# A wait for all issued gathers, once in every eight, on the engine that issues them

### What does this kernel compute?

```
deg = max(segment_sum(1, dst, 6250), 1)
xn = layernorm(x)
agg = segment_sum(xn[src], dst, 6250)                  # 100000 gathered rows
x = x + xn @ W1.T + b1 + (agg / deg) @ W2.T + b2       # graph layer
      + linear_attention(xn; qkv_weight, proj_weight) + proj_bias
x = x + mixture(layernorm(x))      # 8 experts, 2 chosen once for all rows from a pooled row
```

### What was edited?

POOL's loop over the 784 gathers is unrolled when the program is built. Before each gather whose number is a multiple of eight, except the first, POOL now also waits until `arrived` has reached the number of groups issued so far. The size of the ring, the releases and the gathers stay as they were.

```diff
@@ -41,6 +41,7 @@
 XI = 6
 NS = 3
 SKEW = 0
+PACE = 8
 OFF = 3
 LEAD = 6
 G4 = 4
@@ -498,6 +499,8 @@
             for b in range(COLS):
                 if b % U == 0:
                     pool.wait_ge(s["released"], b // U + 1)
+                if b % PACE == 0 and b:
+                    pool.wait_ge(s["arrived"], b // U)
                 fetch(b % R, src_col[:, b:b + 1])
             with pool.If(passes > 1):
                 with pool.Fori(1, passes) as a:
```

### What did one profiled run look like?

One profiled execution on the slowest core, in us unless ns is written; L12 is line 12 of the kernel. 1 busy time (PEld: TensorE's weight loads), 2 busy tenths in 40 slices (PEclk: granted clock), 3 DMA queues, 4 the chain that ended last, 5 costly groups with the idle time before them and its releaser, 6 DMA issues.

```text
span 1986.4 us, 31172 instructions
## 1 busy us (share of the span) xinstructions
PE 1661.3 (84%) x8557; PEld 790.7 (40%) x8558; DVE 1055.8 (53%) x2199; ACT 643.2 (32%) x980; POOL 840.6 (42%) x867
## 2 busy tenths in 40 slices
PE   5999899688887878778888877887777887599997
PEld 3554345333343434333343333343333433244443
DVE  8666122455454555444555445554445555467667
ACT  6787332022121222212222212222122222355554
POOL 2344400555556565556655555555565551000000
PEclk9999899888898988888888888988888888699999
DMA  8533301555556565566655556655666552222332
GB/s 286 165 123 113 98 1 32 148 169 161 175 174 192 174 185 168 164 179 180 184 170 160 167 179 175 180 162 165 179 180 179 167 163 87 101 78 92 106 106 94
DMA packets 113568, 296.02 MB, mean 149 GB/s; under 512 B 18602, under 2 KB 21188, under 8 KB 113260
## 3 DMA queue, kind: packets, MB, share of 16 engines
q0 software_dynamic: 62720, 205.57, 35.8%
q1 hardware_dynamic: 35424, 60.21, 9.0%
q10 hardware_dynamic: 15372, 29.58, 4.2%
HBM read 255.80 MB, written 39.49 MB: 149 GB/s over the span
## 4 chain that ended last, share of the span: by engine, by line
PE 60%; issue 16%; DVE 6%; another core or an unknown queue 4%; ACT 3%; DMA 2%; DVEq 1%; ACTq 0%; SPq 0%
PE bank L522 13%; PE bank L523 13%; PE bank L525 12%; PE bank L582 8%; PE bank L583 7%; DMA work<-in_x 1%; PE bank L677 1%; PE bank L678 1%; PE bank L679 1%; PE bank L772 1%; PE bank L731 1%; PE bank L738 1%; DVE ring L1423 1%; DVE work L1274 0%
## 5 line engine op out<-in xcount | busy, mean ns | idle before, releaser
L495 POOL DMA_INDIRECT ring<-table,src_col x784 | 757.9, 967 | 684.3 <-PE bank L608 352.3
L582 PE MATMUL bank<-ring,onehot 128*128 x830 | 319.7, 385 | 56.4 <-issue 49.1
L583 PE MATMUL bank<-ring,onehot 128*128 x830 | 324.7, 391 | 46.0 <-issue 45.6
L1133 DVE TENSOR_SCALAR dg<-bank 128x1 f32<-128x1 f32 x49 | 7.8, 159 | 440.2 <-PE bank L638 218.0
L522 PE MATMUL bank<-wts,xT 128*128 128x512 f16 x588 | 227.1, 386 | 15.1 <-ACT work L916 11.6
L883 ACT ACTIVATE work<-bank,rd 128x512 f32<-128x512 f32 x49 | 33.7, 688 | 609.0 <-issue 321.6
L523 PE MATMUL bank<-wts,xT 128*128 128x512 f16 x588 | 226.8, 386 | 0.0
L522 PE MATMUL bank<-wts,work 128*128 128x512 f16 x392 | 181.5, 463 | 32.3 <-issue 31.7
L523 PE MATMUL bank<-wts,work 128*128 128x512 f16 x392 | 180.5, 461 | 19.3 <-issue 18.3
L1125 DVE TENSOR_TENSOR onehot<-iota_t,dst_col 128x512 f32 x244 | 169.0, 693 | 47.5 <-DVE iota_t L1119 26.7
L585 PE MATMUL bank<-ones,onehot 128*128 128x1 f16 x830 | 138.5, 167 | 37.5 <-issue 37.0
(11 more groups left out here) (259 smaller groups left out, 2809.3 us busy)
## 6 DMA issues: line engine op xcount, KB each, us to landing
ring<-table,src_col POOLq DMA_INDIRECT x784
x_rows<-work ACTq DMA_DIRECT2D x49, 256.0 KB
work<-in_x ACTq DMA_DIRECT2D x48, 256.0 KB
ring<-x_rows SPq DMA_DIRECT2D x12, 1024.0 KB, 5.3
out_x<-ring SPq DMA_DIRECT2D x12, 1024.0 KB
table<-xT SPq DMA_DIRECT2D x46, 256.0 KB, 2.1
ring<-in_x SPq DMA_DIRECT2D x42, 256.0 KB, 2.8
xT<-in_L_mix_qkv_weight SPq DMA_DIRECT2D x2, 1024.0 KB, 8.5
```

The costliest lines, as they stand in the source:

```text
L495: pool.indirect_dma_start(ring[:, n, :], None, table[:, :], bass.IndirectOffsetOnAxis(ap=ap, axis=0)).then_inc(slot_loaded[n], 16)
L582: mm(ps_agg[:, :], w[:, k, :], rows[:, k, 0:D], start=start, stop=False, skip_group_check=True)
L583: r = mm(ps_agg[:, :], w[:, k, :], rows[:, k, D:2 * D], start=False, stop=stop, skip_group_check=True)
```

### How long did it take before?

| | us |
|---|---|
| median of 3 runs | 1986.02 (1983.63 to 1988.55) |
| the profiled execution | 1988.2, span 1986.4 |
| PE busy | 1661.3 (84%) |
| DVE busy | 1055.8 (53%) |
| POOL busy | 840.6 (42%), of it 757.9 in 784 gathers |
| ACT busy | 643.2 (32%) |
| PE idle before its matmuls of L582, L583, L585, L522, L523, L525, L638, put down to issue | 230.4 (the sum of 49.1, 45.6, 37.0, 33.2, 18.3, 25.9, 21.3) |
| gathers (q0) | 205.57 MB, 35.8% of the 16 DMA engines' span |
| mean granted TensorE clock | 0.906 of full speed |

### What did the forecast say?

TensorE set about 28 us a tile; after the change POOL would bind at 25.3 us, allowing at most 120 us over 48 tiles. Two thirds of that, 80 us, gave 1906 us, range 1830 to 1995.

### Faster or slower?

The kernel needs nearly the same time, 0.21% more.

The changed kernel took 1992.33 us (median of 42 runs), beside 1987.51 us for the kernel before (42 runs). The ratio is 1.0021, with a 95% interval of 1.0012 to 1.003: slower by 0.2%. The forecast was 1906 us. The profiled execution took 1996.66 us, with a span of 1994.9 us.

A forecast was written before the change was run, and what follows sets the result against it.

The forecast's parts named there:

- TensorE paces the kernel before: Aggregation stage: TensorE sets about 28 us a tile, POOL idles about 5.35 us; TensorE's issue waits cost 4.7 us a tile.
- roughly half of that stall: TensorE in aggregation: the mid-burst drain saves 2.3 us of waits and 1.5 us of slow clock, some 3.8 us a tile.
- The cause of that stall: TensorE in aggregation: instruction supply held up while many gathers are in flight; waits total 230 us over the run.
- one of the two waits a tile was put at nothing: POOL's gather loop: one new wait falls on groups long arrived; only the one eight gathers in drains.
- A drain taken as 2.6 us: POOL's mid-burst wait: drains the DMA engines at about the existing pause's 2.6 us, which POOL has idle.
- POOL's loop at 25.3 us a tile: Aggregation after the change: POOL binds at 20.1 + 2.6 + 2.6 = 25.3 us a tile.
- at most 120 us to gain: Aggregation stage: POOL's loop caps the gain at 2.5 us a tile, 120 us over 48 tiles.
- the old pause: POOL's existing 2.58 us pause during its sixteen gathers, counted as 2.6 us in the new loop.
- The rival: Aggregation: stall independent of gathers in flight, last group late by up to 1 us a tile, 2030 us; chance of slower 0.17.

### Why the forecast of a gain was wrong

The main cause of the outcome: the change makes POOL wait twice a tile until all its gathers have landed (a full drain), and only one of the two pays. The one in the middle of POOL's burst of sixteen gathers is worth 4.3%: kept alone it took the kernel to 1904.15 us, from 1988.64 us on the same chip. The second one, at the start of the burst, holds POOL about 4 us where it otherwise paused 1.8 us, some 2 us more a tile on a loop that then sets the pace, and the whole gain is lost: 1992.33 us with both.

**TensorE paces the kernel before, with a stall once a tile while POOL gathers without a break: right.** The forecast had the drain halfway through the burst end roughly half of that stall, and alone it did: issue waits ahead of all but the first matmul of a block went from 181.3 us to 83.5 us, and the mean granted clock from 0.906 to 0.951. With both drains they are 19.1 us, at a clock of 0.925. Asking for all groups but the youngest, which leaves POOL almost unheld (three waits, 8.3 us in all), brought no gain: 1990.65 us, a clock of 0.906, and 227.8 us of issue waits (230.4 us before), those ahead of the first matmul of a block included.

**The cause of that stall, the engine's instruction supply held up by gathers in flight: only in part shown.** What is shown is that full drains shorten it: 181.3 us with none, 83.5 us with one in mid-burst, 19.1 us with two a tile, nothing with four. Halving every gather's bytes hardly changed it (193.4 us of waits against 230.4 us; 1976.31 us against 1988.6 us), so the load in bytes isn't the main cause. Whether it is the number of transfers or packets outstanding, or POOL's own work of issuing them back to back, was not separated, nor was it shown that what TensorE lacks is instructions. The record gives it little support: between 700 and 1600 us, more than 30 tiles, the DMA view has 4 packets in an instruction queue, in the kernel before as in the changed one. The cause of the stall stays open.

**The step that failed: one of the two waits a tile was put at nothing, because tiles take four groups each and it would fall on groups that have long arrived.** It was read from the schedule of the kernel before, in which POOL's sixteenth gather was over some 5 us before the next release. Once the drain in the middle works, POOL is later and TensorE faster; the release is there first, and the groups waited for are the ones just issued. In the changed kernel POOL waits 92 times for arrivals and, after the first tile, three times for a release. The two waits taken singly show it: the one at the start alone hides behind the release and took 1996.22 us (a ratio of 1.0039), while on top of the other it costs 88 us (1992.33 less 1904.15).

**A drain taken as 2.6 us: too low.** That was an existing pause of POOL, not a drain's price. A drain measured 3.77 us on average (346.6 us in 92 waits), and 3.65 us where every fourth gather drains (700.7 us in 192). Most of it is the flight of the youngest gather: in the median a landing comes 3.7 us after the gather's start, some 2.75 us after POOL is done with it, and 0.72 us more pass from the signal to POOL's next gather. The Trainium skill, page "Perfetto Trace Analysis", section "DMA Instruction — SWDGE (GPSIMD)", says that the profiler's end of such an instruction is the end of writing descriptors and not of moving the data; the trace agrees, with 0.95 us for the instruction against 3.7 us to landing. The page "DMA: Bandwidth & Descriptors" of the Trainium skill, section "Anatomy of one DMA — SWDGE (gpsimd) path", gives 2.0 us plus the bytes over 436 GB/s, an estimate of 2.6 us for 256 KB; this trace's 3.7 us is longer, and the measurement decides. SyncE's part is small: with POOL waiting on the transfers' own semaphores the kernel took 1981.52 us, 0.11 us less for each of 97 drains.

**POOL's loop at 25.3 us a tile, and so at most 120 us to gain: a sum for another kernel, and close by luck.** It counted one drain and the old pause, 20.1 + 2.6 + 2.6 us. That describes the kernel with only the middle drain, where one tile took 25.5 us (20.2 + 3.5 + 1.8 us); the drain was longer and the pause shorter than assumed, and the two errors nearly cancel. POOL was not shown to bind there either: the chain of work that ended last is PE for 52% of the span and POOL for 13%. That this kernel took 1904.15 us and the forecast was 1906 us is in good part luck. With both drains it is sixteen gathers of 0.99 us, fourteen gaps of 0.3 us and two drains of 3.77 us: 27.6 us a tile, where 27.8 us was measured in the mean, and 27.2 us in the kernel before, paced by TensorE with its stalls. Four drains a tile gave 2292.15 us in a single run, 6.2 us a tile more, which bears out that this loop is what paces the kernel with two drains or more.

**The rival, that the stall doesn't depend on the gathers in flight and the pause only makes the last group late, by up to 1 us a tile: its first half doesn't hold, its second came true and more.** Drains did shorten the stall, but TensorE's waits moved. Ahead of the first matmul of a block they rose from 49.1 us to 256.6 us, 4.3 us a tile more, because groups now land just when they are needed.

### What carries over to other kernels?

Before pricing an added wait by the idle time that its engine has, work out the new schedule: a wait that hides behind another engine's delay stops hiding once that delay is cured, and the slack read from the old trace can be spent only once. Price a drain by the time to the landing of the youngest transfer, not by the issuing instruction's length or by a pause that happens to stand nearby. Where a periodic wait helps, find out which of its places helps and drop the others: here a full drain once in sixteen gathers, in mid-burst, gave 4.3%, one in eight nothing, and one in four cost 15%.

### What did the runs show of the hardware?

- TensorE waited up to 2.5 us before single instructions, and POOL paused some 2.6 us, when POOL had issued about eight to twelve indirect gathers without a break. Both stayed with half the bytes in each gather (DMA share 0.32 instead of 0.59). One full drain a tile, after eight gathers, took TensorE's waits ahead of all but the first matmul of a block from 181.3 to 83.5 us, and two took them to 19.1 us.
- POOL's pause of 2.58 us, put down to "remote", is no fixed toll of every sixteenth gather: with a drain at every eighth there was none, with one in the middle it was 1.8 us and mostly eight gathers after the drain (24 of 31 times), and without drains mostly twelve gathers after the wait for a release.
- A full drain held POOL 3.65 to 3.77 us in the mean: in the one followed step by step, 3.58 us from the youngest gather's start to its landing, 0.15 us over SyncE, and 0.72 us until POOL's next gather began.
- Waiting for everything but the last four gathers had no measurable effect (ratio 1.0000, interval 0.9982 to 1.0019).
